# Two expert layers: a scatter-add of weighted rows in memory in place of placement tables and combining matmuls

## The chip, the cores and the metric

The kernel runs on one core of a Trainium2 chip. The metric is the device time of one execution in microseconds (us); the time of a kernel is the median of its runs. The core has five engines with their own instruction queues: TensorE (PE, its weight loads PEld), VectorE (DVE), ScalarE (ACT), GpSimd (POOL) and SyncE (SP). They wait for one another only through semaphores. On-chip working memory is SBUF (128 partitions); matmuls write to PSUM, eight banks of 512 float32 per partition.

## The reference

The input x has 2 x 1024 tokens of 128 features. The model is a sandwich of three residual layers:

```python
x = x + 0.5 * experts(layernorm(x))
x = x + attention(layernorm(x))
x = x + 0.5 * experts(layernorm(x))
```

Both expert layers have the same weights. Of 32 experts each token takes the 8 with the largest softmax probabilities, with weights scaled to sum 1. An expert has room for 128 tokens, first come first served; further ones are dropped:

```python
pos = (jnp.cumsum(oh, axis=0) * oh).sum(-1) - 1
buf = jnp.zeros((E, CAPACITY, H)).at[flat_e, pos].set(flat_x, mode='drop')
gate, up = jnp.split(jnp.einsum('ech,efh->ecf', buf, gate_up_proj), 2, axis=-1)
eo = jnp.einsum('ecf,ehf->ech', jax.nn.silu(gate) * up, down_proj)
tok_out = eo.at[flat_e, pos].get(mode='fill', fill_value=0)
out = (tok_out * flat_w[:, None]).reshape(N, TOP_K, H).sum(1)
```

So an expert layer ends in a scatter-add: 32 x 128 weighted rows of 128 features are added to the rows of their tokens.

## The kernel before

The 2048 tokens lie in 16 tiles of 128, one token a partition. The kernel loads x, normalises it, turns it for the router, takes the router's softmax and its eight best, and counts positions with matmuls. Meanwhile it loads the experts' weights in eight chunks of four experts, transposes them on TensorE and stores them to memory (`guT_d`, `dnT_d`), from where both expert layers stream them through two buffers, `gus` and `dns`. Then come the experts of layer one, attention over eight pairs of heads, and the experts of layer two.

**An expert layer** (`experts(k)` in the blocks of TensorE, ScalarE and VectorE) goes over the eight chunks. Because an expert has room for 128 tokens only, the tiles after the first few hold no kept token; VectorE reads the number of tiles that matter, `n` (at least 5), from the data (L718 to L723). For each chunk:

- VectorE writes one-hot tables, for each tile and expert a 128 x 128 table of which token goes to which slot (`onehots`, L729).
- TensorE gathers with them (L994, three bf16 parts of x, into PSUM bank 0) and gathers each slot's token number and weight with the same tables (L998, bank 3). ScalarE copies the gathered tokens to `bufT` (L515).
- TensorE multiplies by gate and up (L1038, banks 1 and 2), ScalarE takes a tanh (L520), VectorE finishes the silu (L767, L770), and TensorE multiplies by down (L1045, bank 1 again).
- VectorE turns the gathered numbers into token numbers `tok` and slot weights `wslot` (`slots`, L745 to L751).
- ScalarE scales the 128 output rows of each expert by their weights and rounds them to the matmul's format (`eoh`, L528); VectorE computes the remainder that the rounding lost (`eol`, L778).
- VectorE writes a placement table for each expert, 128 slots x 768 tokens (`place`, L759). TensorE adds the rows to their tokens by matmuls with these tables, `eoh` and `eol` one after the other (`combine`, L1026), into sums that stay open in PSUM banks 4 to 7 over the whole layer. A second part for the tokens from 768 on runs only if `n` is over 6; it did not run in the profile.

The matmuls of a chunk and the combining of the chunk before it are interleaved by hand: `step(c)` on TensorE issues the gate and up matmuls of c, the gather of c + 1, the down matmuls of c and the combining of c - 1 (L1030 to L1048). Before the gate and up matmuls it waits for `eol` of the chunk before (L1035), since banks 1 and 2 hold one chunk only. The steps run in loops of two chunks (`ring_loop`).

At the end of a layer TensorE closes the sums (L1060), ScalarE copies them to SBUF (`yT`, L537), TensorE turns them token by row (L1067), and VectorE adds them to x in four groups of four tiles (`add_to_x`, L805), followed in the first layer by the statistics of the next normalisation.

SP's queue issues nearly all transfers in program order: x, weights, the row of numbers `iota_s` (L297, 128 x 2048, used by the placement tables), the weight loads and stores of the eight chunks, the attention weights, the staging loads of the expert layers (`stage_weights`, two transfers a chunk once the down matmuls of two chunks before are done), the transfers of attention, and the output. GpSimd's queue holds the small constants, the splitting of x in parts (`split`), six copies of rope weights (L423 to L425), eight fills of attention buffers that wait for x (L431, L432), and the causal masking; during the chunks of an expert layer it has nothing to do.

## Time and profile before

| | |
|---|---|
| median of 3 runs | 644.48 us (643.06 to 645.19) |
| the profiled execution's own time | 642.11 us |
| its span (first to last instruction) | 640.4 us |
| busy: TensorE, VectorE, ScalarE, GpSimd | 539.1, 451.4, 256.4, 111.0 us |
| mean granted TensorE clock | 0.916 |
| moved in memory | 22.81 MB read, 12.06 MB written |

The profile shows one execution. Its span lies 1.71 us below the time of the same execution; what is between them lies before the first and after the last instruction. Times in rows are us from the span's start. "Idle before" is the time an engine stood still ahead of an instruction, with what ended it. The granted clock is a share of TensorE's full speed (1.00 is 2.4 GHz). The chain of waits is followed backwards from the last instruction, at each step to what released it.

### The profile page before, as it was taken

The page shows a single profiled execution, that of the slowest core. Times are in us where ns is not written, and L with a number is a line of the kernel's source. Part 1 is how long each engine was busy: PE and PEld are TensorE (multiplying, and loading weights), DVE is VectorE, ACT ScalarE, POOL GpSimd, SP SyncE. Part 2 cuts the span into 40 slices and gives each one's busy share as a digit, 9 for nine tenths or more (in the row PEclk, how much of TensorE's full clock was granted, in tenths as well). Part 3 has the DMA queues.
Part 4 walks back from the last instruction along what each step waited for, and adds up shares of the span by engine and source line. Part 5 has one row for each costly group of instructions (what it writes and reads, how often), then busy time and mean ns, then how long its engine had stood idle before and what let it go on. Part 6 is the DMA issues. An engine that isn't in the chain of part 4 may idle for free.

```text
span 640.4 us, 11179 instructions
## 1 busy us (share of the span) xinstructions
PE 539.1 (84%) x3347; PEld 339.0 (53%) x3347; DVE 451.4 (70%) x1418; ACT 256.4 (40%) x409; POOL 111.0 (17%) x200
## 2 busy tenths in 40 slices
PE   2877999836956899999999999999998556899986
PEld 1745777723334455555555555555543452567765
DVE  5865898776755957676868677676830668788874
ACT  2523212222671054656555545556476230212212
POOL 1700000046430011212121212212122150000000
PEclk9689999875988789999999999999999856899998
DMA  8694122010551000000000000000020000112102
GB/s 224 184 259 135 48 66 74 2 49 0 197 200 76 21 2 26 26 22 29 11 27 19 26 26 26 27 25 26 2 76 0 1 1 1 38 38 74 41 33 67
DMA packets 28189, 35.57 MB, mean 56 GB/s; under 512 B 6608, under 2 KB 18288, under 8 KB 28016
## 3 DMA queue, kind: packets, MB, share of 16 engines
q1 hardware_dynamic: 27472, 34.73, 17.3%
q8 instruction: 24, 0.39, 0.3%
q10 hardware_dynamic: 672, 0.28, 0.2%
q14 instruction: 21, 0.17, 0.1%
HBM read 22.81 MB, written 12.06 MB: 54 GB/s over the span
## 4 chain that ended last, share of the span: by engine, by line
PE 67%; DVE 19%; issue 5%; ACT 5%; DMA 2%; SPq 1%; POOL 1%; DVEq 0%; ACTq 0%; POOLq 0%
PE ps L1151 12%; PE ps L1213 11%; PE ps L994 10%; PE ps L1186 9%; PE ps L1026 7%; PE ps L1038 5%; DVE mxh L862 3%; PE ps L1045 3%; DVE xn L649 2%; DVE summed L859 2%; PE ps L1147 2%; PE ps L939 2%; ACT probs L607 1%; PE ps L998 1%; PE ps L946 1%
## 5 line engine op out<-in xcount | busy, mean ns | idle before, releaser
L607 ACT ACTIVATE probs<-ps 128x1024 f32<-128x1024 f32 (+2 forms) x192 | 148.3, 810 | 140.4 <-PE ps L1186 140.3
L862 DVE TENSOR_REDUCE mxh<-ps 128x1 f32<-128x512 f32 (+2 forms) x176 | 117.1, 688 | 55.3 <-PE ps L1151 52.1
L1151 PE MATMUL ps<-Kst,Qst 120*128 120x512 f32 (+3 forms) x384 | 135.5, 421 | 7.7 <-DVE mxh L862 4.3
L1151 PEld LDWEIGHTS ps<-Kst,Qst 120*128 120x128 f32 x384 | 69.3, 198 | 66.4 <-DVE mxh L862 25.0
L1186 PE MATMUL ps<-Qst,Kst 121*128 121x512 f32 (+3 forms) x384 | 96.4, 357 | 1.8 <-ACT probs L607 1.7
L471 POOL TENSOR_SCALAR_AFFINE_SELECT probs<-probs 128x256 f32<-128x256 f32 x128 | 52.0, 406 | 244.8 <-ACT probs L607 244.2
L859 DVE CUSTOM_DVE_ANT_0 summed<-ps,maskf 128x384 f32<-128x384 f32 (+1 forms) x128 | 75.8, 620 | 19.1 <-PE ps L1151 17.5
L1213 PE MATMUL ps<-probs,Vst 128*32 128x512 f32 (+3 forms) x768 | 81.9, 498 | 1.2 <-POOL probs L471 1.2
L1186 PEld LDWEIGHTS ps<-Qst,Kst 121*128 121x128 f32 x384 | 67.5, 192 | 22.3 <-ACT probs L607 7.3
L994 PE MATMUL ps<-onehot,xp 128*128 128x512 bf16 (+1 forms) x264 | 71.4, 395 | 6.4 <-DVE onehot L729 6.0
L729 DVE TENSOR_SCALAR onehot<-iotab,posm 128x128 bf16<-128x128 bf16 (+1 forms) x352 | 58.9, 250 | 2.5 <-issue 1.7
L515 ACT ACTIVATE bufT<-ps 128x512 f32<-128x512 f32 x16 | 9.6, 597 | 73.0 <-PE ps L998 73.0
L1038 PE MATMUL ps<-bufT,gus 128*96 128x128 f32 x256 | 33.4, 287 | 5.5 <-DVE eol L778 4.8
L939 PE MATMUL ps<-sq,xn 128*128 128x128 f32 x64 | 14.9, 395 | 26.1 <-DVE xn L649 25.1
L759 DVE TENSOR_SCALAR place<-iota_s,tok 128x768 fp32r<-128x768 f32 x64 | 35.5, 610 | 0.7 <-PE ps L1026 0.5
L1026 PE MATMUL ps<-place,eoh 128*128 128x512 f32 (+1 forms) x128 | 35.7, 362 | 0.0
L1038 PEld LDWEIGHTS ps<-bufT,gus 128*96 128x96 f32 x256 | 30.6, 172 | 7.3 <-DVE eol L778 5.2
L1026 PE MATMUL ps<-place,eol 128*128 128x512 f32 (+1 forms) x128 | 34.4, 351 | 0.0
L998 PEld LDWEIGHTS ps<-info,onehot 128*128 128x128 bf16 (+1 forms) x352 | 22.1, 98 | 22.6 <-issue 3.0
L994 PEld LDWEIGHTS ps<-onehot,xp 128*128 128x128 bf16 (+1 forms) x264 | 20.7, 99 | 20.2 <-issue 10.1
L520 ACT ACTIVATE th<-ps 96x512 f32<-96x512 f32 x16 | 9.5, 593 | 54.0 <-PE ps L1038 54.0
L1213 PEld LDWEIGHTS ps<-probs,Vst 128*32 128x32 f32 x768 | 15.2, 108 | 25.2 <-issue 20.4
(144 smaller groups left out, 635.5 us busy)
## 6 DMA issues: line engine op xcount, KB each, us to landing
gus<-guT_d SPq DMA_DIRECT2D x14, 384.0 KB, 3.5
wgn<-in_L_ffn_gate_up_proj SPq DMA_DIRECT2D x8, 384.0 KB, 4.7
guT_d<-gus SPq DMA_DIRECT2D x8, 384.0 KB, 4.4
Kst<-kn_d SPq DMA_DIRECT2D x32, 96.0 KB
Qst<-qn_d SPq DMA_DIRECT2D x32, 96.0 KB
dns<-dnT_d SPq DMA_DIRECT2D x14, 192.0 KB, 3.3
qn_d<-nh SPq DMA_DIRECT2D x8, 256.0 KB, 2.3
kn_d<-nh SPq DMA_DIRECT2D x8, 256.0 KB, 2.6
```

Of the source, the lines that this page charges most:

```text
L471: e.affine_select(block, block, [[0, 2], [1, P]], ALU.is_ge, zero, base=0, channel_multiplier=-1).then_inc(masked, 1)
L607: e.activation(probs[n % RING][:, 2 * b:2 * b + 2, lo:BANK], ps[:, 2 * b:2 * b + 2, lo:BANK], ACT.Exp, scale=SCALE).then_inc(probs_ready, 1)
L729: ins = e.tensor_scalar(onehot[:, bass.ds(t, 1), q, :].rearrange("p o c -> p (o c)"), iotab[:, :], posm[:, bass.ds(t, 1), bass.ds(c * CE + ...
L759: e.tensor_scalar(place[q][:, 0:NEAR], iota_s[:, 0:NEAR], tok[p][:, q:q + 1], None, ALU.is_equal).then_inc(placed, 1)
L859: e.tensor_tensor_reduce(summed[m % RING][:, 0:w], s, maskf[:, BANK - w:BANK], 1.0, LOWEST, ALU.add, ALU.max, to).then_inc(mx_ready, 1)
L862: e.tensor_reduce(to, s.rearrange("p (q k) -> p q k", k=w), AX.X, ALU.max).then_inc(mx_ready, 1)
L994: e.matmul(ps[:, 0, :], xp[:, bass.ds(t, 1), part, :].rearrange("p o d -> p (o d)"), onehot[:, bass.ds(t, 1), :, :].rearrange("p o e c -> ...
L1026: ins = e.matmul(ps[:, 4 + o // BANK, 0:m], w[p][:, q, :], place[q][:, o:o + m], start=False, stop=False, skip_group_check=True)
L1038: ins = e.matmul(ps[0:F, bank, q * CAP:(q + 1) * CAP], gus[p][:, q, half, :], bufT[p][:, q, :], start=True, stop=True)
L1151: ins = e.matmul(ps[:, bank, i * w:(i + 1) * w], Qst[p][h][0:ROWS, column(b, jt * P):column(b, jt * P) + P], Kst[p][h][0:ROWS, column(b, o ...
L1186: ins = e.matmul(ps[:, 2 * b + h, lo:BANK], Kst[p][h][0:ROWS + 1, column(b, kt * P):column(b, kt * P) + P], Qst[p][h][0:ROWS + 1, column(b ...
L1213: ins = e.matmul(ps[VW * q:VW * (q + 1), 4 + j, lo:BANK], Vst[p][:, b * TB + kt, h, :], probs[n % RING][:, q, lo:BANK], start=(n == OPENS[ ...
```

## The change

The weighted rows are no longer placed by matmuls. For each sum there is a table in memory with one row per token and 128 spare rows, `y_d`, 2176 x 128 float32; there are two such sums (`NSUM`) for each of the two expert layers. SP zeroes the two of the first layer at the start, ahead of the weight loads, and those of the second layer at the start of attention, by a transfer from 512 bytes of zeros per partition that are read 17 times. `iota_s` shrinks to 128 columns.

GpSimd gets the new function `add_rows(k)`. For each expert it issues one indirect transfer: 128 rows of 512 bytes from SBUF, each added by the DMA to the row of memory whose number stands in `rows`. Experts alternate between the two sums, and a transfer to a sum waits until the one before it to the same sum has landed (`y_added`). In the first layer `add_rows` stands ahead of the rope copies, in the second it is the last on GpSimd's queue.

`slots` computes the row numbers as unsigned integers: a filled slot its token, an empty slot a spare row of its own. For this the gathered tile number is stored less 16, on GpSimd (`split`). `wslot`, `rows` and the scaled outputs `eo` (float32, no second part) lie in four buffers (`DEEP`), so ScalarE and VectorE may run four chunks ahead of the adds. Gate, up and down outputs alternate between two sets of banks (1, 4; 2, 5; 6, 7).

After the last add of a layer SP loads both sums back in four groups (`load_sums`), and VectorE adds the two and then the result to x. The loops of two chunks are written out. Placement tables, `eol`, `combine`, the open sums, `yT` and its transposes go. Nothing is changed in routing, gathering, the expert matmuls or attention.

```diff
-            e.dma_start(iota_s[:, :], iota.broadcast_to([P, N])).then_inc(iota_in, 16)
+            e.dma_start(iota_s[:, :], iota[:, 0:P].broadcast_to([P, P])).then_inc(iota_in, 16)
+            def zero_sums(k):
+                for a in range(NSUM):
+                    nothing = zerosb[:, 0:2 * D].bitcast(F32).unsqueeze(1).broadcast_to([P, NT + 1, D])
+                    e.dma_start(y_d[k][a].rearrange("(p r) d -> p r d", p=P), nothing).then_inc(y_zeroed[k], 16)
+            e.wait_ge(memsets, 3)
+            zero_sums(0)
...
+            def load_sums(k):
+                for a in range(NSUM):
+                    e.wait_ge(y_added[a], 16 * (CE // NSUM) * NCH * (k + 1))
+                for g in range(NG):
+                    for a in range(NSUM):
+                        e.dma_start(ys[a][:, g * TG:(g + 1) * TG, :],
+                                    y_d[k][a][g * TG * P:(g + 1) * TG * P].rearrange("(t p) d -> p t d", p=P)).then_inc(y_in[g], 16)
...
+            def add_rows(k):
+                e.wait_ge(y_zeroed[k], 16 * NSUM)
+                for c in range(NCH):
+                    u = k * NCH + c
+                    e.wait_ge(eo_ready, u + 1)
+                    e.wait_ge(slots_ready, 2 * (u + 1))
+                    for q in range(CE):
+                        a, n = q % NSUM, u * (CE // NSUM) + q // NSUM
+                        if n >= 1:
+                            e.wait_ge(y_added[a], 16 * n)
+                        e.indirect_dma_start(out=y_d[k][a][:, :], out_offset=bass.IndirectOffsetOnAxis(ap=rows[u % DEEP][:, q:q + 1], axis=0),
+                                             in_=eo[u % DEEP][:, q, :], in_offset=None, compute_op=ALU.add).then_inc(y_added[a], 16)
+            add_rows(0)
...
                     for q in range(CE):
-                        ins = e.activation(eoh[p][:, q, :], ps[:, 1, q * D:(q + 1) * D], ACT.Copy, scale=wslot[p][:, q:q + 1])
-                    ins.then_inc(eoh_ready, 1)
+                        ins = e.activation(eo[u % DEEP][:, q, :], ps[:, DOWN[p], q * D:(q + 1) * D], ACT.Copy, scale=wslot[u % DEEP][:, q:q + 1])
+                    ins.then_inc(eo_ready, 1)
...
-                        e.tensor_scalar(place[q][:, 0:NEAR], iota_s[:, 0:NEAR], tok[p][:, q:q + 1], None, ALU.is_equal).then_inc(placed, 1)
...
+                    e.scalar_tensor_tensor(out=rows[u % DEEP][:, :], in0=tokm[:, :], scalar=float(N), in1=spare[:, :],
+                                           op0=ALU.add, op1=ALU.add).then_inc(slots_ready, 1)
...
-                        ins = e.scalar_tensor_tensor(out=eol[p][:, q, :], in0=ps[:, 1, q * D:(q + 1) * D], scalar=wslot[p][:, q:q + 1],
-                                                     in1=eoh[p][:, q, :], op0=ALU.mult, op1=ALU.subtract)
...
+                            e.wait_ge(y_in[g], 16 * NSUM * (n // 2 + 1))
+                            e.tensor_tensor(ys[0][:, t, :], ys[0][:, t, :], ys[1][:, t, :], ALU.add).then_inc(half_added, 1)
+                            e.wait_ge(half_added, u + 1)
+                            e.tensor_tensor(x[:, t, :], x[:, t, :], ys[0][:, t, :], ALU.add).then_inc(added, 1)
...
-                    if not first:
-                        combine(c - 1, 1 - p)
```

## Rows read from the trace of the kernel before

**Rows 1.** The page, chain that ended last, shares of the span by line.

```profile
PE ps L1151 12%; PE ps L1213 11%; PE ps L994 10%; PE ps L1186 9%; PE ps L1026 7%; PE ps L1038 5%; DVE mxh L862 3%; PE ps L1045 3%; DVE xn L649 2%; DVE summed L859 2%; PE ps L1147 2%; PE ps L939 2%; ACT probs L607 1%; PE ps L998 1%; PE ps L946 1%
```

**Rows 2.** Busy time by stretch: length, PE, PEld, DVE, ACT, POOL, clock, DMA share, GB/s.

```profile
0.00:16.00 16.00, 3.98 (x17) 3.15 (x18) 8.97 (x50) 4.77 (x7) 2.55 (x13) 1.00 0.88 224
16.00:40.00 24.00, 18.90 (x123) 15.79 (x121) 20.17 (x72) 11.72 (x19) 11.32 (x10) 0.72 0.82 222
60.00:118.00 58.00, 57.41 (x450) 43.54 (x451) 50.75 (x207) 14.01 (x36) 0.00 (x0) 0.97 0.19 61
```

**Rows 3.** Chain in order of time, one chunk of layer one: start, us, what.

```profile
106.09 2.79 PE ps L1026 x16
108.88 1.81 PE ps L1038 x16
...
115.41 2.78 PE ps L1026 x16
```

**Rows 4.** The same chain, the tail of layer one.

```profile
123.27 7.07 PE ps L1026 x32
...
136.31 0.57 DVE x L805
```

**Rows 5.** Timeline of both expert layers: start, us, engine, line, operation.

```profile
50.70 1.04 PE L975 MATMUL ps<-zerosb 128*128 128x512 bf16 x4 [0.94 <-ACT dns L546]
...
58.23 1.14 ACT L528 ACTIVATE eoh<-ps,wslot 128x128 fp32r<-128x128 f32 x4 [0.40 <-PE ps L1045]
...
553.88 1.15 ACT L528 ACTIVATE eoh<-ps,wslot 128x128 fp32r<-128x128 f32 x4 [0.40 <-PE ps L1045]
...
599.17 1.91 PE L1038 MATMUL ps<-bufT,gus 128*96 128x128 f32 x16
...
609.35 1.96 PE L1038 MATMUL ps<-bufT,gus 128*96 128x128 f32 x16
...
635.64 1.28 DVE L805 TENSOR_TENSOR x<-x,ps 128x512 f32<-128x512 f32 x2 [0.22 <-PE ps L1067]
```

**Rows 6.** Groups by line, 60 to 118 us: busy us, mean ns of one.

```profile
L729 DVE TENSOR_SCALAR onehot<-iotab,posm 128x128 bf16<-128x128 bf16 (+1 forms) x120 | 20.0, 251 | 0.0
L759 DVE TENSOR_SCALAR place<-iota_s,tok 128x768 fp32r<-128x768 f32 x24 | 13.2, 609 | 0.0
...
L778 DVE SCALAR_TENSOR_TENSOR eol<-ps,wslot,eoh 128x128 fp32r<-128x128 f32 x27 | 7.6, 345 | 5.4 <-ACT eoh L528 5.4
```

**Rows 7.** DMA issues: KB each, median us from issue to landing.

```profile
wdn<-in_L_ffn_down_proj SPq DMA_DIRECT2D x8, 192.0 KB, 5.6
...
wat<-in_L_attn_W_kv_down SPq DMA_DIRECT2D x1, 64.0 KB, 2.9
...
wat<-in_L_attn_W_o SPq DMA_DIRECT2D x1, 64.0 KB, 2.0
```

**Rows 8.** Groups by line, 0 to 170 us, GpSimd's widest copies.

```profile
L406 POOL CAST info<-tokinfo_s 128x512 bf16<-128x512 f32 x2 | 3.1, 1660 | 0.0
```

**Rows 9.** Timeline, TensorE's wait for weights ahead of the position counts.

```profile
29.01 1.54 PE L954 MATMUL ps<-sq,wgn 96*128 96x96 f32 x8 [1.67 <-DMA wdn<-in_L_ffn_down_proj]
```

**Rows 10.** Timeline at the start: the loads of x and VectorE's first work.

```profile
0.81 2.08 SPq L275 DMA_DIRECT2D x<-in_L_attn_x  x4
...
4.55 0.87 DVE L633 BATCH_NORM_STATS2 stats<-x 128x6 f32<-128x128 f32 x4 [4.55 <-DMA x<-in_L_attn_x]
...
6.06 0.87 DVE L633 BATCH_NORM_STATS2 stats<-x 128x6 f32<-128x128 f32 x4 [0.64 <-DMA x<-in_L_attn_x]
```

**Rows 11.** Timeline, TensorE after a pause.

```profile
60.59 2.80 PE L1038 MATMUL ps<-bufT,gus 128*96 128x128 f32 x16 [2.40 <-DVE eol L778]
```

**Rows 12.** The stretch of these matmuls, columns as in rows 2.

```profile
60.60:63.40 2.80, 2.80 (x17) 2.67 (x18) 2.80 (x19) 0.00 (x0) 0.00 (x0) 0.68 0.29 108
```

**Rows 13.** Timeline, VectorE's first and second normalisation.

```profile
10.93 4.19 DVE L649 TENSOR_SCALAR xn<-x,mv,rstd 128x128 f32<-128x128 f32 x16
...
141.16 12.42 DVE L649 TENSOR_SCALAR xn<-x,mv,rstd 128x128 f32<-128x128 f32 x16
```

More of the change, by code:

```diff
@@ L111, in build @@
         dnT_d = nc.dram_tensor("dnT_d", [NCH, F, CE * D], F32).ap()
+        y_d = [[nc.dram_tensor(f"y{k}{a}_d", [N + P, D], F32).ap() for a in range(NSUM)] for k in range(2)]
         kn_d = nc.dram_tensor("kn_d", [3, NH * HD, N], F32).ap()
@@ L172, in build @@
         idx = sb("idx", [P, CE, 8], F32, moe)
-        tok = [sb(f"tok{p}", [P, CE], F32, moe) for p in range(RING)]
-        wslot = [sb(f"wslot{p}", [P, CE], F32, moe) for p in range(RING)]
-        wtmp = sb("wtmp", [P, CE], F32, moe)
+        tokm = sb("tokm", [P, CE], F32, moe)
+        spare = sb("spare", [P, CE], F32, moe)
+        rows = [sb(f"rows{r}", [P, CE], mybir.dt.uint32, moe) for r in range(DEEP)]
+        wslot = [sb(f"wslot{r}", [P, CE], F32, moe) for r in range(DEEP)]
         th = sb("th", [F, CE, CAP], F32, moe)
@@ L178, in build @@
         hT = sb("hT", [F, CE, CAP], F32, moe)
[L179 to L182 removed]
+        eo = [sb(f"eo{r}", [P, CE, D], F32, moe) for r in range(DEEP)]
+        ys = [sb(f"ys{a}", [P, NT, D], F32, moe) for a in range(NSUM)]
         moe.close()
@@ L788, in experts @@
-                ring_loop(e, step, 1, NCH - 4)
-                step(NCH - 3, 1)
-                step(NCH - 2, 0, ahead=1)
-                step(NCH - 1, 1, ahead=0)
-                place_slots(NCH - 1, 1)
+                for c in range(NCH):
+                    step(c)
             def add_to_x(n):
@@ L971, in experts @@
             def experts(k):
-                def open_sums():
-                    for j in range(NC):
-                        e.matmul(ps[:, 4 + j, :], zerosb[:, 0:P], zerosb[:, :], start=True, stop=False, skip_group_check=True)
-                if k == 1:
-                    open_sums()
                 e.wait_ge(nact_ready, k + 1)
@@ L1039, in step @@
                     ins.then_inc(gu_done, 1)
-                    if not last:
+                    if c + 1 < NCH:
                         gather(c + 1, 1 - p)
                     e.wait_ge(silu_step, 2 * u + 3)
-                    e.wait_ge(dns_in[p], 16 * (k * NCH // RING + h + 1))
+                    e.wait_ge(dns_in[p], 16 * (u // RING + 1))
+                    if u >= RING:
+                        e.wait_ge(eo_ready, u - 1)
                     for q in range(CE):
-                        ins = e.matmul(ps[:, 1, q * D:(q + 1) * D], hT[:, q, :], dns[p][:, q, :], start=True, stop=True)
+                        ins = e.matmul(ps[:, DOWN[p], q * D:(q + 1) * D], hT[:, q, :], dns[p][:, q, :], start=True, stop=True)
                     ins.then_inc(eo_done, 1)
-                    if not first:
-                        combine(c - 1, 1 - p)
                 gather(0, 0)
@@ L1053, in experts @@
                     e.wait_ge(w_copied, 2 * NCH + 2)
-                    open_sums()
-                step(0, 0, 0, first=True)
-                ring_loop(e, step, 1, NCH - 2)
-                step(NCH - 1, 1, (NCH - 1) // RING, last=True)
-                combine(NCH - 1, 1)
-                for j in range(NC):
-                    ins = e.matmul(ps[:, 4 + j, :], zerosb[:, 0:P], zerosb[:, :], start=False, stop=True, skip_group_check=True)
-                ins.then_inc(y_done, 1)
-                for g in range(NG):
-                    e.wait_ge(yT_ready, k * NC + g + 1)
-                    e.wait_ge(added, 2 * k * NG + g + 1)
-                    for q in range(TG):
-                        t = g * TG + q
-                        ins = e.transpose(ps[:, g % RING, q * D:(q + 1) * D], yT[:, t * P:(t + 1) * P], ident)
-                    ins.then_inc(y_turned, 1)
+                for c in range(NCH):
+                    step(c)
             e.wait_ge(consts_in, 32)
```

135 lines of the change are left out of this document (54 added, 81 removed).

## The prediction

> **What bounds the kernel now.** I read the chain of waits first: nearly all of its lines are TensorE's, and the combining matmuls L1026, which the change removes, hold 7% [rows 1]. The table by stretches says what sort of stage this is: from 60 to 118 us, in the first layer's experts, TensorE is busy for 57.41 of 58 us, VectorE for 50.75, the DMA engines for 0.19, and GpSimd not at all [rows 2]. The chain over one chunk of the first layer gives the order of work there: L1026 from 106.09 to 108.88, the gate and up matmuls, five tiles of gathering, the down matmuls, and L1026 again at 115.41 [rows 3]. A chunk lasts 115.41 - 106.09 = 9.3 us, 2.8 of them combining. The chain after the last chunk is the tail: 32 combining matmuls, 7.07 us, then the closing zeros, copy, transposes, and the additions to x, the last ending at 136.88 [rows 4]. In the second layer the last addition ends at 636.92, and two chunks are 609.35 - 599.17 = 10.2 us apart, since six tiles are gathered [rows 5].
>
> **What is removed.** Per chunk TensorE loses 2.8 us, VectorE four placement tables (13.2 us for 24, so 2.2 us) and four low parts (7.6 us for 27, so 1.1 us), together 3.3 us [rows 6]. TensorE alone would then pace a chunk at 9.3 - 2.8 = 6.5 us in the first layer and 7.4 in the second. VectorE's 50.75 us fall on 58/9.3 = 6.2 chunks, 8.1 us each; without the 3.3, and with one small slot operation more (0.2), 5.0 us are left, of them 3.3 for 20 one-hots (20.0 us for 120, [rows 6]); with 24 one-hots in the second layer, 5.7. Both stay beside TensorE. The opening zeros (1.0 us, [rows 5]) go from the first layer's path; the second layer's lie before its routing ends, and count nothing. The tail loses its second combining, zeros, copy and transposes. The new banks for gate, up and down outputs let the next chunk start before the old one is scaled.
>
> **What is added on GpSimd's queue.** Each expert's rows become one indirect transfer of 128 x 512 B = 64 KB, read, added and written back in memory. The four of a chunk alternate between two sums, and each waits until the one before it on its sum has landed. With T the time from one issue to the landing that lets the same sum go on, a chunk takes 2T, unless making the descriptors alone takes over T/2. Behind the waiting instruction stand the next chunk's adds and, in the first layer, six small copies of rope weights that TensorE wants only after the next normalisation; behind GpSimd wait ScalarE and VectorE, which may run four chunks ahead, then TensorE. So a slow T paces the whole stage.
>
> The trace has no GpSimd-issued transfer. From below: a 64 KB load on SP's queue (w_o) lands 2.0 us after its issue, with no row numbers and no addition, so T is hardly under 2.0. From above: the slowest landing of a load in the table is 5.6 us (the down weights, in a crowded stretch), and two GpSimd casts of 512 columns took 1.66 us each; 5.6 + 1.7 = 7.3 us [rows 7, 8]. I take T = 4.6 us: 2.9 for moving the data, the slower of the two 64 KB rows, because this transfer reads twice and then writes; and 1.7 for GpSimd making 128 descriptors with looked-up addresses, by the row of its own wide operation. That a processor makes them speaks for the long side.
>
> **What is added on SP's queue.** Ahead of the weights, two zeroing transfers of 2176 rows, 1088 KB each, stand where the 1024 KB of iota (now 64 KB) stood: 1216 KB more. At 224 GB/s for a DMA share of 0.88, a full share moves 255 GB/s, so 4.8 us; the DMA engines are idle for 1.9 + 4.3 = 6.2 us in the first 40 us [rows 2]. But the weight loads are queued behind, and TensorE waited 1.67 us for one of them ahead of the position counts that routing needs [rows 9]. I take 1.5 us, between nothing and that DMA time, 5. The second layer's zeroing is issued early in attention, before shifts that are wanted a whole head pair later: nothing; without that cover, 2176 / 255 = 8.5 us.
>
> **The new tail.** After the last add lands, SP loads two sums, 2 MB in eight transfers of 256 KB. The loads of x at the start are of that size and form: the first was ready 3.7 us after its issue, the second 1.5 us after the first [rows 10]. At the full share a further one takes 256/255 = 1.0 us. So 3.7 + 7 x 1.0 = 10.7, and two additions of 0.65 us for the last group: T to last addition 12.0 us, between 9 and 3.7 + 7 x 1.5 + 1.3 = 15.5.
>
> **Sum.** First layer: the first scaling ended at 58.23 + 1.14 = 59.37, and comes 1.04 earlier: 58.3. Sixteen T are 73.6, the tail 12.0: 143.9, against 136.9, +7.0. Second layer: 553.88 + 1.15 = 555.0; + 73.6 + 12.0 = 640.6 against 636.9, +3.7. With the zeroing's 1.5, +12.2 us. The steps after each last addition stay: the GpSimd fills that lengthen the first normalisation wait for x now as before, and the final stores too. The profiled execution took 642.11 us (span 640.4), so 654.3; the median of the runs is 2.4 us above it: **656.7 us**. Every 1 us on T is worth 32 us, and the sign turns at T = 4.6 - 12.2/32 = **4.2 us**.
>
> TensorE will idle about 2.7 us a chunk. It has such a pause of 2.4 us before 60.59: the gate and up matmuls behind it took 2.80 us, and the granted clock was 0.68 over them, between the levels of 1.2 and 2.4 GHz [rows 11, 12]. Were every matmul of a chunk as slow, 6.5 / 0.68 = 9.6 us would just pass 2T = 9.2; the clock has to fall for a part only, so I count nothing.
>
> **Rival A, TensorE paces (faster).** If T is at most 3.1, GpSimd keeps up. For it: the 2.0 us rows and the idle DMA engines. First layer: the last scaling ends at 58.3 + 7 x 6.5 = 103.8, and with 2T (T = 2.0) + 12.0 the layer at 119.8, a gain of 17.1. Second: 555.0 + 7 x 7.4 + 4.0 + 12.0 = 622.8, a gain of 14.1. With the zeroing, -29.7: 615 us. The Trainium skill, page "DMA: Bandwidth & Descriptors", section on the anatomy of one DMA, gives GpSimd-issued transfers 2.0 us and the bytes at 436 GB/s, an estimate of 2.15 us here; by it this rival would hold; no run yet shows it, and it is said of plain transfers.
>
> **Rival B, GpSimd paces, but T is 3.1 to 4.15 (faster).** At 3.6 the sum is 12.2 - 32: 625 us. For it: the middle of the bounds' lower part. Against: the added read.
>
> **Rival C, the shared SBUF access (slower).** VectorE's normalisation of 16 tiles took 4.19 us alone, and 12.42 us while GpSimd's fills ran without pause [rows 13]: 776 ns for 262, three times. If descriptor making does the same to the one-hots, they take 9.9 us a chunk (11.9 in the second layer) and VectorE paces at 9.9 + 1.7 = 11.6 (13.6). It decides where VectorE's chunk passes 2T, so once the one-hots take over 9.2 - 1.7 = 7.5 us. First layer: 58.3 + 7 x 11.6 + 9.2 + 12.0 = 160.7, +23.8; second: 555.0 + 7 x 13.6 + 9.2 + 12.0 = 671.4, +34.5; with the zeroing +59.8: 704 us. Against it: GpSimd waits for landings half the time. The Trainium skill, page "SBUF — State Buffer", § on the shared port pair, calls it an exclusive lock that also starves GpSimd's descriptor making; the two normalisations agree with the lock, and nothing here shows the starving.
>
> **Rival D, T over 5.5.** Row numbers read one by one, or the added read queued behind weights: at 7.3 the sum is 12.2 + 32 x 2.7 = +98.6: 743 us.
>
> **Chances.** Forecast (T 4.3 to 5.5, so 647 to 686) 0.33; C 0.10; D 0.12; A 0.15; B 0.24; T at 4.15 to 4.3, within 0.3% (2 us, about what a measurement here can tell from no change), 0.06. Slower 0.55, same 0.06, faster 0.39. The range, 614 to 728, leaves out the half of D beyond T = 6.8 and what a tail at its bounds of 9 or 15.5 us, and a zeroing at 0 or 5, add to the ends of A and C.
>
> **What would show it.** Right: in steady state the gate and up matmuls start 9.2 us apart in both layers, VectorE and ScalarE waiting for GpSimd's transfers, with TensorE idle; the last x addition about 12 us after the last add. Wrong: 6.5 and 7.4 us apart (A); one-hots over 300 ns each and VectorE full (C); GpSimd's queue busy without waits, its descriptors then being the pace; weights late before the position counts, the zeroing then costing more.

## The result and the profile after

The changed kernel is slower: 653.64 us median (651.76 to 656.31) against 644.84 for the kernel before on the same chip, a ratio of 1.0143, 95% interval 1.0101 to 1.0186. Run again at the end beside other kernels it gave 1.0152 (1.0111 to 1.0193). The forecast was 656.7 us, slower.

The profiled execution took 656.31 us, with a span of 654.5. First, from the page, the chain that ended last, by engine and by line; then, from the groups by line, the new group of adds (busy us, mean ns, idle time before with what ended it).

```profile
PE 44%; DVE 18%; DMA 12%; POOL 10%; issue 9%; ACT 4%; SPq 2%; DVEq 0%; POOLq 0%; ACTq 0%
PE ps L1133 12%; PE ps L1195 11%; POOL y_d L453 9%; PE ps L1168 9%; DMA y_d<-eo,rows 8%; DVE xn L687 3%; DVE mxh L887 3%; PE ps L1010 2%; DVE summed L884 2%; PE ps L1129 2%; PE ps L970 2%; DMA ys<-y_d 2%; ACT probs L645 1%; PE ps L963 1%; DVE stats L671 1%
L453 POOL DMA_INDIRECT y_d<-eo,rows x64 | 99.5, 1555 | 107.2 <-ACT eo L570 69.8 <-DMA y_d<-eo,rows 19.2 <-issue 18.1
```

Against [rows 1], the combining matmuls (7%) are gone from the chain, and the gathering and the gate and up matmuls have all but left it. In their place stand GpSimd's adds (9%), their landings (8%) and part of "issue". In the group, each of the 64 adds holds GpSimd for 1555 ns, and of its idle time 19.2 us are waits for landings and 18.1 us pauses between one instruction and the next that no wait explains ("issue").

The table by stretches, layer one's experts (columns as in [rows 2]):

```profile
40.00:67.00 27.00, 20.42 (x163) 15.02 (x164) 15.31 (x73) 8.17 (x16) 0.00 (x0) 0.87 0.66 184
67.00:104.00 37.00, 36.74 (x335) 26.43 (x339) 29.22 (x145) 12.81 (x33) 25.19 (x17) 1.00 0.57 121
104.00:136.00 32.00, 3.54 (x23) 3.02 (x21) 1.89 (x6) 4.04 (x10) 25.86 (x22) 0.56 0.38 35
```

TensorE still works without pause until 104 us and then has 3.54 us of work in 32: it is through with its chunks, and half of GpSimd's 32 adds are still to come. Its gate and up matmuls, two neighbouring chunks of layer one and two of layer two:

```profile
71.33 1.91 PE L1033 MATMUL ps<-bufT,gus 128*96 128x128 f32 x16
77.80 1.91 PE L1033 MATMUL ps<-bufT,gus 128*96 128x128 f32 x16
...
573.96 1.91 PE L1033 MATMUL ps<-bufT,gus 128*96 128x128 f32 x16
581.51 1.91 PE L1033 MATMUL ps<-bufT,gus 128*96 128x128 f32 x16
```

They start 6.47 us apart in layer one and 7.35 to 7.65 in layer two (7.55 in the two lines): the adds do not slow TensorE down, they only come after it. The timeline of GpSimd at the beginning and at the end of those adds (in square brackets the idle time before one, and what ended it):

```profile
67.05 1.75 POOL L453 DMA_INDIRECT y_d<-eo,rows  x1 [38.09 <-ACT eo L570]
69.10 1.56 POOL L453 DMA_INDIRECT y_d<-eo,rows  x1 [0.30 <-issue]
70.96 1.56 POOL L453 DMA_INDIRECT y_d<-eo,rows  x1 [0.30 <-issue]
72.83 1.56 POOL L453 DMA_INDIRECT y_d<-eo,rows  x1 [0.30 <-issue]
76.30 1.56 POOL L453 DMA_INDIRECT y_d<-eo,rows  x1 [1.91 <-DMA y_d<-eo,rows]
...
90.17 1.55 POOL L453 DMA_INDIRECT y_d<-eo,rows  x1 [1.89 <-DMA y_d<-eo,rows]
92.03 1.55 POOL L453 DMA_INDIRECT y_d<-eo,rows  x1 [0.30 <-issue]
95.50 1.55 POOL L453 DMA_INDIRECT y_d<-eo,rows  x1 [1.91 <-DMA y_d<-eo,rows]
...
129.12 1.55 POOL L453 DMA_INDIRECT y_d<-eo,rows  x1 [0.31 <-issue]
130.98 1.55 POOL L453 DMA_INDIRECT y_d<-eo,rows  x1 [0.30 <-issue]
```

So there are two regimes. While SP stages weights (until about 100 us), GpSimd waits for landings. After that it waits for nothing but itself: an add every 1.86 us, 1.55 held and 0.30 of pause, a chunk in some 7.8 us with the step to the next. The chain over the end of the layer, where [rows 4] stood:

```profile
132.84 3.26 DMA y_d<-eo,rows
136.10 0.02 issue
136.12 0.02 SPq L333
136.13 0.03 issue
136.16 0.39 SPq L336
...
137.70 4.56 DMA ys<-y_d
...
147.47 0.69 DVE x L830
```

The last add lands 3.26 us after its issue began, the sums are loaded from 136.16 on, and the last addition to x ends at 148.16, against 136.88 before. In layer two the first add is issued at 568.71, the loads of the sums begin at 640.12, and the last addition ends at 651.82, against 636.92.

The start of the layer is late too. The timelines of VectorE, GpSimd and TensorE around the first normalisation:

```profile
10.43 7.04 DVE L687 TENSOR_SCALAR xn<-x,mv,rstd 128x128 f32<-128x128 f32 x16
...
12.81 0.29 POOL L439 CAST iotab<-iota_s 128x128 bf16<-128x128 f32 x1 [5.88 <-DMA iota_s<-in_iota]
13.05 1.67 POOL L427 CAST info<-tokinfo_s 128x512 bf16<-128x512 f32 x1
14.81 2.50 POOL L428 TENSOR_SCALAR info<-tokinfo_s 128x512 bf16<-128x512 f32 x1
...
14.92 1.11 PE L963 MATMUL ps<-sq,xn 128*128 128x128 f32 x4 [1.18 <-DVE xn L687]
...
20.56 6.87 PE L970 MATMUL ps<-gateT,xnT 128*128 128x32 f32 x32
...
56.70 3.61 PE L1033 MATMUL ps<-bufT,gus 128*96 128x128 f32 x16 [1.47 <-ACT dns L584]
```

VectorE's normalisation took 7.04 us where it took 4.19 before [rows 13], with GpSimd's casts and the change's new operation L428 inside it; in the trace of before the casts began at 15.47, behind the long row of numbers, when it was over. The router's matmuls L970 took 6.87 us (4.24 before), the first one-hots began at 46.18 in place of 40.57, and the first gate and up matmuls took 3.61 us (1.91 before).

### The profile page after: what moved, and what is told of

It reads as the page before. It is cut to its first block, busy times and chain, and to the rows that moved or that the text cites. A ratio compares the mean times of both kernels' runs of the same rounds, so it can differ in the third digit from the quotient of the medians.

```text
span 654.5 us, 9944 instructions
## 1 busy us (share of the span) xinstructions
PE 483.1 (74%) x3026; PEld 296.3 (45%) x3043; DVE 408.9 (62%) x1314; ACT 252.2 (39%) x401; POOL 212.2 (32%) x264
## 4 chain that ended last, share of the span: by engine, by line
PE 44%; DVE 18%; DMA 12%; POOL 10%; issue 9%; ACT 4%; SPq 2%; DVEq 0%; POOLq 0%; ACTq 0%
PE ps L1133 12%; PE ps L1195 11%; POOL y_d L453 9%; PE ps L1168 9%; DMA y_d<-eo,rows 8%; DVE xn L687 3%; DVE mxh L887 3%; PE ps L1010 2%; DVE summed L884 2%; PE ps L1129 2%; PE ps L970 2%; DMA ys<-y_d 2%; ACT probs L645 1%; PE ps L963 1%; DVE stats L671 1%
## 5 line engine op out<-in xcount | busy, mean ns | idle before, releaser
L453 POOL DMA_INDIRECT y_d<-eo,rows x64 | 99.5, 1555 | 107.2 <-ACT eo L570 69.8
L1010 PE MATMUL ps<-onehot,xp 128*128 128x512 bf16 (+1 forms) x249 | 66.8, 389 | 9.0 <-DVE onehot L767 7.5
L767 DVE TENSOR_SCALAR onehot<-iotab,posm 128x128 bf16<-128x128 bf16 (+1 forms) x352 | 60.3, 281 | 3.0 <-issue 2.3
L828 DVE TENSOR_TENSOR ys<-ys 128x512 f32<-128x512 f32 x8 | 5.5, 686 | 63.9 <-DMA ys<-y_d 63.9
L963 PEld LDWEIGHTS ps<-sq,xn 128*128 128x128 f32 x64 | 10.3, 198 | 69.3 <-DVE xn L687 64.0
L1195 PEld LDWEIGHTS ps<-probs,Vst 128*32 128x32 f32 x768 | 15.2, 108 | 25.1 <-issue 20.3
L687 DVE TENSOR_SCALAR xn<-x,mv,rstd 128x128 f32<-128x128 f32 x48 | 23.7, 807 | 0.1
```

Source lines behind the costliest of these rows:

```text
L453: e.indirect_dma_start(out=y_d[k][a][:, :], out_offset=bass.IndirectOffsetOnAxis(ap=rows[u % DEEP][:, q:q + 1], axis=0), in_=eo[u % DEEP][ ...
L687: e.tensor_scalar(xn[:, t, :], x[:, t, :], mv[:, t, 0:1], rstd[:, t:t + 1], ALU.subtract, ALU.mult).then_inc(xn_ready, 1)
L767: ins = e.tensor_scalar(onehot[:, bass.ds(t, 1), q, :].rearrange("p o c -> p (o c)"), iotab[:, :], posm[:, bass.ds(t, 1), bass.ds(c * CE + ...
L1010: e.matmul(ps[:, 0, :], xp[:, bass.ds(t, 1), part, :].rearrange("p o d -> p (o d)"), onehot[:, bass.ds(t, 1), :, :].rearrange("p o e c -> ...
L1195: ins = e.matmul(ps[VW * q:VW * (q + 1), 4 + j, lo:BANK], Vst[p][:, b * TB + kt, h, :], probs[n % RING][:, q, lo:BANK], start=(n == OPENS[ ...
```

## Experiments

Theories at the outset: the adds' pace is set half by landings that queue behind staged weights (W) and half by GpSimd's own time for an add; the late first add comes from GpSimd's casts (A), or from the zeroing ahead of the weights (Z).

**1. The casts later.** GpSimd's cast of the row numbers, and so those behind it, wait for the end of the normalisation.

```diff
+            e.wait_ge(xn_ready, NT)
             e.tensor_copy(iotab[:, :], iota_s[:, 0:P]).then_inc(bf_consts, 1)
```

> In the changed kernel the first one-hot starts at 46.2 us, in the kernel before at 40.6, and the first normalisation (16 tiles) took 7.0 us in place of 4.2. Here GpSimd's three casts wait until the normalisation is done; everything else, the zeroing included, stays. Theory A: the casts, which now start at 12.8 us because the short row of numbers lands early, hold up VectorE through the SBUF access that the two share, and TensorE, which pauses for it, falls to the lower clock in the router's matmuls. Then the normalisation is back at 4.2 us, the first one-hot at 40.6 to 41.5, and the whole 4.5 to 5.5 us faster than the changed kernel. Rival Z: the zeroing of 2 MB ahead of the weights is what is late. Then the first one-hot stays at 45 to 46 us and the time within 1 us of the changed kernel's 653.6.

The timelines of VectorE and GpSimd:

```profile
10.77 4.19 DVE L688 TENSOR_SCALAR xn<-x,mv,rstd 128x128 f32<-128x128 f32 x16
...
15.10 0.29 POOL L440 CAST iotab<-iota_s 128x128 bf16<-128x128 f32 x1 [8.13 <-DVE xn L688]
15.34 1.63 POOL L427 CAST info<-tokinfo_s 128x512 bf16<-128x512 f32 x1
```

The normalisation is at 4.19 us again, the first one-hots at 40.68, the first add at 61.45 in place of 67.05: A, for the start of the layer. For the time it is a miss. The expected 4.5 to 5.5 us would be a ratio of about 1.005 to 1.007, and it fell only from 1.0143 to 1.0127 (1.0082 to 1.0171); why so little stays open.

The delay has two parts. The normalisation took 6.98 to 7.22 us in all eight profiles with early casts and 4.18 or 4.19 in all five with late ones, so some 3 us belong to the casts. The router's matmuls took 6.87 or 6.88 us in seven of the eight and 3.96 in one, the second profile of the changed kernel, where the first one-hots began at 42.71; with late casts they took 3.66 to 4.29. So they are slow behind early casts in most profiles and in none behind late ones. Theory A put that down to a lower clock. The same matmuls did take 6.88 us in layer two of the kernel before, at a granted clock of 0.50, but the row of the changed kernel shows 1.00 over its 6.87 us. So that cause isn't shown.

**2. The zeroing later**, after the last weight load.

```diff
-            e.wait_ge(memsets, 3)
-            zero_sums(0)
             ring_loop(e, load_and_store, RING, NCH - RING - 1)
...
                 load_weights(NCH - RING + p, p, p)
+                if p == RING - 1:
+                    e.wait_ge(memsets, 3)
+                    zero_sums(0)
```

> The zeroing of the first layer's sums is issued after the last weight load in place of ahead of the weights. Theory A (the casts) says the first one-hot stays at 45.5 to 46.2 us and the time within 1 us of 653.6. Rival Z (the zeroing's transfers delay the weights) says the first one-hot returns to 40.6 to 42 us and the time falls by 4.5 to 5.5 us. Both allow a loss if the zeroing now ends later than the first scaled rows.

Ratio 1.0279 (1.0227 to 1.0330). The one-hots began at 45.80 all the same, so the early zeroing had not held up routing: Z falls. Experiment 1 says the same: there the zeroing stays ahead of the weights, and the one-hots began at 40.68, against 40.57 before the change. Where the zeroing now stood, the last weight stores queued behind it, TensorE waited 5.98 us ahead of its first gate and up matmuls, and the first add came at 72.51.

**3. Staged weights cut to an eighth**: the staging loads of both layers take 16 partitions of 128 (so the expert weights are mostly left out).

```diff
-e.dma_start(flat3(gus[p][:, :, :, :]), guT_d[bass.ds(c, 1)]...
+e.dma_start(flat3(gus[p][0:16, :, :, :]), guT_d[bass.ds(c, 1), 0:16]...
```

> The staging loads of the expert weights fetch 16 of 128 partitions only (the other 112 keep the chunk before, so the experts compute with other weights); all waits and the number of transfers stay. While weights are staged the changed kernel's adds start 1.86 us apart and then wait 1.3 to 3.0 us for a landing; after the last staging load they start 1.86 us apart nearly without such waits. Theory W: the landings wait behind the weights on the same DMA engines. Then the waits for landings go, 64 adds run at 1.86 us and 0.4 to 0.7 more per chunk, each layer from first add to last landing takes 64 to 66 us in place of 69.1 and 71.4, and the time falls by 8 to 12 us. Rival R: a landing takes 4.6 us by itself, for reading, adding and writing, and the later half is fast for another reason (TensorE and VectorE idle). Then nothing changes by over 2 us.

Ratio 1.0057 (1.0029 to 1.0085). The adds take 64.6 and 65.5 us a layer in place of 69.1 and 71.4, and waits for landings fall from 19.2 to 10.1 us. W holds: staged weights lengthen the landings, by 4.5 and 5.9 us a layer. The time fell less than the 8 to 12 us expected, by 0.0086 of the ratio or some 5.5 us. T is still 4.0 to 4.1.

**4. Half the rows** in each add (the other 64 of each expert are left out).

```diff
-ap=rows[u % DEEP][:, q:q + 1] ... in_=eo[u % DEEP][:, q, :]
+ap=rows[u % DEEP][0:P // 2, q:q + 1] ... in_=eo[u % DEEP][0:P // 2, q, :]
```

> Each add carries 64 of its 128 rows (the other half of every expert's rows is left out of the sums). An add held GpSimd for 1.55 us and the next followed 0.30 us later. If the time goes to the rows, one by one, it falls to 0.8 to 1.0 us, the start distance to 1.1 to 1.3, and the pace passes to the landings or to TensorE (chunks of 6.5 and 7.4 us): 15 to 30 us faster in all. If it is a fixed price of an instruction, it stays over 1.4 us and the gain comes from landings alone, under 8 us.

**5. A plain write** in place of the addition (the sums are left out).

```diff
-compute_op=ALU.add).then_inc(y_added[a], 16)
+compute_op=ALU.bypass).then_inc(y_added[a], 16)
```

> The 64 transfers of a run write their rows plainly in place of adding them (so the sums are left out: each row of a table holds only what was written last). The question is what the added read costs. Theory R (the read of the old row is on the way to the landing): issue to landing falls from 3.3 us by 0.4 us or more, GpSimd waits for fewer landings, and the adds of a layer, 69.1 and 71.4 us from the first issue to the last landing, fall to 62 to 67. Theory F (what an indirect transfer costs is GpSimd making its descriptors, and a fixed way to the landing): the 1.55 us that it holds GpSimd stays within 0.05, the landing stays at 3.1 us or more, and the adds of a layer stay over 67 us. By both, 1.55 us should hardly change, since it is the same count of rows.

The group of the adds, first of experiment 4 (half the rows), then of experiment 5 (plain write):

```profile
L453 POOL DMA_INDIRECT y_d<-eo,rows x64 | 89.8, 1403 | 100.7 <-ACT eo L570 68.0 <-DMA y_d<-eo,rows 18.2 <-issue 14.2
```

```profile
L453 POOL DMA_INDIRECT y_d<-eo,rows x64 | 61.8, 966 | 109.8 <-ACT eo L570 77.5 <-DMA y_d<-eo,rows 26.1 <-issue 6.1
```

Half the rows save GpSimd 1555 - 1403 = 152 ns: 2.4 ns a row, so about 1.25 us of an add are a price per instruction. The ratio fell to 0.9987 (0.9953 to 1.0021), by some 10 us where under 8 were expected: 64 x 152 ns are 9.7 us of GpSimd's own time, while the waits for landings stayed (18.2 us against 19.2). The adds took 62.6 and 64.5 us. The median way from issue to landing fell from 3.3 to 3.0 us, so half the rows took only some 0.15 us off the part behind GpSimd's.

The plain write was a miss for both theories in one point: they had GpSimd's share unchanged, but it holds GpSimd for 966 ns, so the addition costs 589 ns of GpSimd's time, 37.7 us over 64. The chain over the end of its layer one has the last landing:

```profile
115.82 0.30 issue
116.12 2.22 DMA y_d<-eo,rows
118.34 0.02 issue
```

From issue to landing 2.22 us, against 3.26 with the addition: 1.04 us more, 0.59 of them on GpSimd and 0.45 behind it. So the addition lengthens the way to the landing (theory R) and GpSimd's own part as well; which step of either it is, the trace doesn't show. The adds fell to 52.7 and 55.5 us up to the loads of the sums, below the 62 to 67 of theory R, and the single execution took 627.42 us against 642.5 for before.

**6. Four matmuls with zeros** ahead of the first gate and up matmuls.

```diff
+                    for j in range(4):
+                        e.matmul(ps[:, 7, :], zerosb[:, 0:P], zerosb[:, :], start=True, stop=True, skip_group_check=True)
                 for c in range(NCH):
```

> Four matmuls with zeros into a bank that is not yet in use are put back ahead of the first gate and up matmuls of the first layer, where the kernel before opened its sums. Theory K (the first gate and up matmuls, 3.61 us against 1.91 before the change, were slow because TensorE came out of a pause with a lowered clock, which the four opening matmuls had been there to use up): they take about 1.9 us again, and the first add is issued 1 to 1.7 us earlier than 67.05, at 65.4 to 66.0. Theory L (they were slow because of something else, such as the weights or the stretch's own late start): they stay over 3 us, and the first add stays within 0.5 us of 67.05, or comes later by the four matmuls' 1 us.

The gate and up matmuls took 1.91 us, and the first add came at 65.60 (a single execution, 655.13 us). That looks like K, but it isn't settled: without the four matmuls the same group, after the same pause of 1.47 or 1.48 us, took 1.96 us in the profiles of experiments 1, 5 and 7 and of the second run of the changed kernel, and 3.46 to 3.61 in those of the first run and of experiments 3 and 4 (in experiment 2 it was 3.70 after a pause of 5.98). The granted clock over these matmuls was 0.53 in the first profile of the changed kernel and 1.00 in its second. So the clock fell there in some executions and not in others, and with the four matmuls in none of the five profiles that have them.

**7. Four sums** in place of two in each layer.

```diff
-NSUM = 2
+NSUM = 4
...
+                            for a in range(1, NSUM):
```

> Four sums in place of two in each layer, so that a transfer waits for the landing of the one four before it. Theory W (waits for landings beside staged weights cost some 10 us a layer; descriptors, 1.86 us a transfer, cost the rest): no gap between two transfers of a chunk is over 2 us, the adds of a layer, 69.1 and 71.4 us, fall to 61 to 64. Eight more loads of 256 KB and two more additions a group lengthen the tail from 12 to some 20 to 21 us, so the layers' ends hardly move (within 2 us, but for the zeroing of 2176 KB more, which stands ahead of the first weights: between 0 and 9 us later), and the time is that of the change or up to 9 us more. Theory L (landings do not pace, or take longer when four are under way): the adds of a layer stay over 67 us, and the time rises by 14 us or more.

What GpSimd's adds waited for, in us in all, times, and the longest:

```profile
POOL y_d L453 <- ACT eo L570: 69.6, 6, 36.0
POOL y_d L453 <- issue: 16.5, 54, 0.3
POOL y_d L453 <- DVE wslot L789: 0.6, 2, 0.3
POOL y_d L453 <- DMA y_d<-eo,rows: 0.6, 2, 0.3
```

Waits for landings are gone (0.6 us of 19.2), and the adds take 61.3 us in each layer, 31 steps of 1.87 and a landing: W again, and the floor of this design. The tail grew from 12.0 to 20.3 us, and the ratio is 1.0205 (1.0165 to 1.0245).

**8 to 11. Both without the longer tail.** The rest put these parts together: the later casts, the four matmuls, and more than two sums in the first chunks of a layer only, the further ones being loaded and added to x while the adds to the first two go on.

```diff
-                        a, n = q % NSUM, u * (CE // NSUM) + q // NSUM
+                        a = TABLE[k][c * CE + q]
+                        n = adds_before(a, k, c * CE + q)
...
+                for g in range(NG):
+                    for a in range(LAST, NSUM):
+                        e.dma_start(ys[a][:, g * TG:(g + 1) * TG, :], ...).then_inc(y_early[g], 16)
```

Experiment 8, four sums at first in layer two only:

> Three edits together: GpSimd's cast of the row numbers waits until the first normalisation has ended; the four matmuls with zeros stand ahead of the first gate and up matmuls; and in the second layer the adds of the first five chunks go to four sums, those of the last three to two, while the other two are loaded and added to x before the last add has landed. If the parts are right as the traces read them: first add of layer one at 59.7 to 60.5 us in place of 67.05 (5.6 by the cast, up to 1.7 by the clock); adds of layer two 61 to 64 us in place of 71.4; tail 12 us as now. So layer one ends 7 us earlier than 148.2, at some 141, layer two 15 to 17 us earlier than 651.8, at 635 to 637; ratio to the kernel before 0.985 to 0.998. The rival: early loads and early zeroing collide with landings and with attention's loads, or the clock falls in the longer idle time; then layer two ends at 640 or later and the ratio is 1.000 or more.

Ratio 1.0007 (0.9987 to 1.0026), layer one's end at 139.47, layer two's at 636.78: layer two's end as expected, layer one's 1.5 us earlier still, the ratio not. The expected ratio did not go with the expected ends: 636.78 is where the last addition of the kernel before ends (636.92), so no gain was to be had.

Experiment 9, in both layers:

> As the kernel with three edits (late cast, four matmuls with zeros, four sums in the first five chunks of layer two), but layer one has four sums in its first five chunks too, all zeroed ahead of the weights. If the waits for landings are what is left to gain: adds of layer one 61 to 64 us in place of 68.2, first add at 58 to 59.5 us, last x addition of layer one at 132 to 135 in place of 139.5, layer two as there but 5 to 7 us earlier, at 629 to 633; ratio to the kernel before 0.986 to 0.995. The rival: with the weights' own traffic the second pair of zeroings holds up the first weights, or the early loads collide with the last adds and loads as they did in layer two (last add held 2.2 us, its landing 4.5 us); then layer one ends at 137 or later and the ratio stays at 0.997 or more.

Ratio 0.9963 (0.9938 to 0.9988), less than expected. With four zeroings at the start TensorE waited 5.91 us for weights at 30.27, the first add came at 62.17 (58.08 in experiment 8, with two), and layer one ended at 139.32.

Experiment 10, three sums in both layers:

> The same with three sums in place of four in the first five chunks of both layers, so one sum less to zero and half as much to load early. A transfer then waits for the landing of the one three before it, 3 x 1.86 = 5.6 us earlier, where landings beside staged weights were at most 6.1. If collisions of the early loads with the last adds matter: the last add is held under 1 us and the last landing comes 1 to 3 us earlier than with four, at adds of 61 to 63 us in both layers; ratio 0.982 to 0.993, and not above the four sums' one. If three sums do not cover the landings: waits for landings of 5 us or more in all, adds of 64 to 67 us, and a ratio above the four sums' one.

Ratio 0.9910 (0.9879 to 0.9941), 637.27 us against 643.03: faster than both kernels. The first add is at 58.98, layer one ends at 135.52, layer two at 631.18. The adds take 64.2 and 64.5 us, so the ratio is as expected and the adds are not (61 to 63). What held them, in the timelines of GpSimd and SP and then in the chain of waits:

```profile
109.84 1.55 POOL L474 DMA_INDIRECT y_d<-eo,rows  x1 [0.30 <-issue]
111.27 2.07 SPq L349 DMA_DIRECT2D ys<-y_d  x4
113.90 1.55 POOL L474 DMA_INDIRECT y_d<-eo,rows  x1 [2.50 <-DMA y_d<-eo,rows]
115.75 1.95 POOL L474 DMA_INDIRECT y_d<-eo,rows  x1 [0.30 <-issue]
```

```profile
109.84 3.30 DMA y_d<-eo,rows
```

That looks like a collision with the early load at 111.27, and the next expectation takes it for one. But the add of 109.84 landed after 3.30 us, about as fast as one with nothing beside it (3.26). The wait comes from the table of sums: the 28th add is the last with three sums and goes to the first of them, the 29th is the first with two and goes to the first as well, so it has to wait for its neighbour. In layer two the same pair is 5.03 us apart, against 4.06 here; there about 1 us can be the load's.

Experiments 8 to 10 had the further sums in seven chunks, not five as their expectations say: the constant's name was used a second time further down in the kernel. Experiment 11 has five, and so, besides the earlier loads, no two neighbouring adds on one sum:

> In the kernels before this one the number of chunks with more than two sums was not five, as their expectations say, but seven: another constant of the same name further down, with the value 7, took its place. So their early loads could start only when the 27th or 28th add had landed, as the traces show (111.3 us and 606.7 us with three sums), and ran beside the last adds: one add was held 2.5 and 3.5 us more than the others. Here it is three sums in five chunks as meant: the third sum's last add is the 18th of 32, so its loads should start near 95 and 591 us, some 16 us earlier, beside no staged weights. If the collision cost the time: no add of the last two chunks is held over 1 us, the adds of each layer take 60.5 to 62.5 us from first issue to last landing in place of 64.1 and 64.4, each layer ends 1.5 to 3.5 us earlier, and the ratio is 0.982 to 0.990. If something else holds the adds there, such as fetching instructions, the adds stay over 63.5 us and the ratio at 0.990 or more.

```profile
93.65 2.04 SPq L349 DMA_DIRECT2D ys<-y_d  x4
94.17 1.55 POOL L474 DMA_INDIRECT y_d<-eo,rows  x1 [0.30 <-issue]
96.97 1.55 POOL L474 DMA_INDIRECT y_d<-eo,rows  x1 [1.26 <-ACT eo L592]
102.07 1.55 POOL L474 DMA_INDIRECT y_d<-eo,rows  x1 [3.54 <-DMA y_d<-eo,rows]
```

A miss: the loads came early as meant, and the adds beside them were held there instead, 3.54 us for the add of 102.07, whose predecessor on the same sum (94.17) took over 7 us to land. The adds take 66.0 and 66.1 us against 64.2 and 64.5 with seven chunks, and the ratio is 0.9963 (0.9938 to 0.9989). Here the load of 1 MB did delay the adds that landed beside it, and with two sums from the sixth chunk on more of the other landings show. Seven chunks with three sums, and no two neighbours on one sum, were not tried together.

**The changed kernel again.**

> The changed kernel unaltered, beside the one above on the same chip. Both theories expect the ratio found before, 1.0143, within its interval, 1.010 to 1.019; the adds of a layer at 68 to 72 us and the first add of layer one at 65.5 to 67.5 us. The first gate and up matmuls tell whether TensorE's clock falls in every execution (over 3 us, as in four of seven kernels without the four matmuls) or in some (about 1.96 us, as in three).

First add at 63.16, adds 68.3 and 68.6 us a layer, span 649.9, ratio 1.0152: the ratio as expected; the first add came 2.3 us earlier than the expectation's lower end, and the first gate and up matmuls took 1.96 us.

## Why the prediction was right, point by point

The sign and the time came out as forecast, and GpSimd's adds are what a layer ends with, as forecast. That the time came within some 3 us of 656.7 is in part luck: terms were off in opposite directions. Span after less span before was forecast as +12.2 and is 654.5 - 640.4 = +14.1 in the first profile, 649.9 - 640.4 = +9.5 in the second (the changed kernel again):

| term | forecast | first profile | second profile |
|---|---|---|---|
| first add of layer one at | 59.8 | 67.05 (+7.3) | 63.16 (+3.4) |
| adds of layer one, to the loads of the sums | 73.6 | 69.1 (-4.5) | 68.3 (-5.3) |
| tail of layer one | 12.0 | 12.0 | 13.2 (+1.2) |
| from there to layer two's first add | 418.1 | 420.6 (+2.5) | 422.6 (+4.5) |
| adds of layer two | 73.6 | 71.4 (-2.2) | 68.6 (-5.0) |
| tail of layer two | 12.0 | 11.7 (-0.3) | 11.2 (-0.8) |
| from its end to the span's | 3.5 | 2.7 (-0.8) | 2.7 (-0.8) |

The differences sum to +2.0 and -2.8, which within rounding leads from 12.2 to the spans measured. The sign, too, rests less on T than the forecast had it: by its own sum a T of 4.28, as in the second profile, gives 12.2 - 32 x 0.32 = +2.0 us. The rest of the 8.8 us measured (653.64 - 644.84) came from the first add and from attention, which cost more than the forecast gave them.

- **How the adds pace the layer** came out otherwise than forecast. Gate and up matmuls 9.2 us apart, with TensorE idle 2.7 us a chunk, were to show it; they are 6.47 and 7.35 to 7.65 us apart, the figures that were to speak for rival A, and from about 100 us on GpSimd is busy without waits, another of the signs named against the forecast. The four buffers explain it: with T = 4.32 a chunk of adds takes 8.6 us, so GpSimd falls back some 2.2 us a chunk, and over eight chunks TensorE never uses up its lead of four. The idle time stands at the end of the layer and not in each chunk; the sum is the same, since the layer ends with the last add either way. The 6.5 and 7.4 us that TensorE was to need for a chunk were right.
- **T.** Forecast 4.6, measured 69.1 / 16 = 4.32 and 71.4 / 16 = 4.46, or 4.27 and 4.29 in the second profile. The step that failed is its making: not 2.9 us of data and 1.7 of descriptors, one after the other, in every add. An add held GpSimd for 1.55 us, and the whole way to the landing was 3.26 us with nothing beside it, so 1.7 were left for the transfer, little of it by the number of rows (experiment 4); a pause of 0.30 before the next issue was not counted. The rest of T is landings beside staged weights (experiments 3 and 7) and, after the staging, GpSimd itself: 2 x 1.86 = 3.7 us for two adds. The forecast named that case, descriptors taking over T/2, and did not count it; it holds for half of each layer. The Trainium skill, page "DMA: Bandwidth & Descriptors", section on the anatomy of one DMA, led to an estimate of 2.15 us. The trace agrees for the plain write (2.22 us) and not for the add (3.26), for which that section has no figure of its own: the doubt that kept the forecast from it was right.
- **The first add** is where the prediction failed. It took 1 us off for the opening zeros and put 1.5 on for the zeroing. The zeroing cost nothing that can be seen (experiments 1 and 2): waits for weights of 1.82 and 1.87 us are there [rows 9], beside VectorE's routing. What cost was, first, the shortened `iota_s`, whose earlier landing was not weighed: GpSimd's casts begin at 12.81 and not at 15.47, inside VectorE's normalisation, and the first one-hots come 5.6 us later than before (2.1 in the second profile). From there to the gate and up matmuls it took 0.6 and 1.8 us more than forecast; the opening zeros' 1.04 us were not won back in full, as a wait of 1.47 us for ScalarE's `dns` stands in their place. The slow gate and up matmuls added 1.7 us in the first profile, and from the scaled rows to the first issue there are 0.84 us that the forecast left out.
- **The tail**: 12.0 us from the last landing, which the sixteen T hold, to the last addition, by rows of the loads of x; the trace gives 12.0 and 11.7, and 13.2 and 11.2 in the second profile. The term holds.
- **Attention** was to stay; it and the routing behind it took 2.5 to 4.5 us longer. Again 0.8 us of that is the step from the scaled rows to the first issue. The mean granted clock fell from 0.916 to 0.872, but that is the expert layers' idle ends (0.75 over 67 to 148 us, against 0.95 over 60 to 137 before); over the 300 us in the middle of attention it is 0.92, 1.00 and 1.00 by hundreds in both. Whether the second zeroing or something else took the rest was not tried.
- **Rival A** (TensorE paces, T at most 3.1) is refuted for layer one by the floor of 61.3 us in experiment 7, where no landing is waited for: four adds at 1.86 are 7.4 us, over TensorE's 6.5. In layer two they equal TensorE's 7.4. It is nearly what the plain write would give: 2.22 + 0.30 = 2.5 us for two transfers once no weights are staged, layer one's 52.7 us being seven of TensorE's chunks, 45.2, and 7.5. Between A and the change lies the addition.
- **Rival B** needed T under 4.15. Experiment 3 gets there (4.04 and 4.09) and is still not faster, since the sign's turning point was worked out with a first add 7 us earlier.
- **Rival C** put GpSimd's descriptor making against the one-hots. The group of after, 60 to 110 us, has as many of them as [rows 6], and they took 21.0 us against 20.0:

```profile
L767 DVE TENSOR_SCALAR onehot<-iotab,posm 128x128 bf16<-128x128 bf16 (+1 forms) x120 | 21.0, 299 | 0.0
```

 So it falls as a pace: VectorE was busy 29.22 of 37 us. Some one-hots were held all the same, up to 596 ns beside the adds where none took over 255 before; the median is 246 against 251, the mean 299 against 251, just short of the 300 that the prediction named as a sign. GpSimd's adds took 1.54 to 1.58 us beside a busy VectorE (the first 1.75). The Trainium skill, page "SBUF — State Buffer", section "SBUF: two separate sides", says that GpSimd can't write descriptors while VectorE runs an operation in a two-port mode. These adds show none of that starving; in which mode the one-hots run is not shown here. The overlap that did cost is that of GpSimd's casts with the normalisation (experiment 1).
- **Rival D** (T over 5.5) appears for single adds only, beside other loads (experiment 11).

## What to carry to other kernels

An indirect add has a price per instruction on GpSimd, 1.86 us here for 128 rows whatever hides its data; multiply it by the count before anything else, and compare it with the stage it must hide under (6.5 and 7.4 us a chunk here, against 4 x 1.86). Several destinations remove the waits for landings, but each must be zeroed and read back, and both can delay other work: three, of two to four tried, did best here. Where their number changes, look that two neighbours don't fall on one destination. An engine that runs ahead by buffers hides a slower one behind it until the end of the stage: read the pace from the slower engine's own queue. A transfer that a change makes shorter releases its waiters earlier; look at what these then run beside.

## What was not expected of the hardware

- The addition in an indirect transfer costs GpSimd 589 ns of 1555, and rows hardly count (2.4 ns each).
- Between two adds in a row GpSimd issued nothing for 0.30 us, and for 0.5 to 0.7 at most steps from one chunk to the next: 18.1 us in 49 pauses.
- Landings of adds took 3.26 us alone (2.22 without the addition), and one took over 7 us beside a 1 MB load (experiment 11).
- After the same pause of 1.47 or 1.48 us the same matmuls took 1.96 us in four profiles and 3.46 to 3.61 in three others. In two executions of the changed kernel it was 3.61 us at a granted clock of 0.53 and 1.96 at 1.00: the clock is not the same in each execution of the same program.
